# Projections ahead of the scores, sums copied ahead of an exponential, weight steps spread out

## The chip, the cores and the metric

The kernel runs on one NeuronCore of a Trainium2 chip. The metric is the device time of one execution in microseconds. The kernel before takes 480.7 us (median of 3 runs, 480.43 to 480.8). The engines are called by their names: TensorE (PE in the profile, its weight loads PEld), VectorE (DVE), ScalarE (ACT), GpSimd (POOL), and SyncE (SP), which only issues DMAs here; a q behind a name means what an engine's sequencer issues, as SPq.

## The reference, cut to what matters

A block of attention and a small linear layer, each followed by an added residual and a layer norm, on x of 2048 tokens by 128 features. Attention is causal with 16 heads of 8 features. Keys and values go through a latent space of 64, and the scores are divided by the root of 64:

```python
Q = (hidden_states @ Wq.T).reshape(b, t, h, d)
latent_k = hidden_states @ Wk_down.T
latent_v = hidden_states @ Wv_down.T
q_lat = jnp.einsum('bthd,hdl->bthl', Q, q_to_latent)
logits = jnp.einsum('bthl,bsl->bhts', q_lat, latent_k) / math.sqrt(l)
logits = jnp.where(causal[None, None], logits, jnp.float32(-1e+30))
attn = jax.nn.softmax(logits, axis=-1)
ctx_lat = jnp.einsum('bhts,bsl->bhtl', attn, latent_v)
heads = jnp.einsum('bhtl,hld->bthd', ctx_lat, v_up)
out = heads.reshape(b, t, h * d) @ Wout.T
```

The linear layer rounds its input and its weights to fp8 (e4m3, clipped at 448) ahead of an exact product, and adds a bias. The weights' rounding is what the code calls quantise_weights.

## The kernel before, in words

**Work units.** The 2048 queries are four chunks c of 512 (CW). A unit u is one head of one chunk, chunk after chunk, 64 units. A unit of chunk c has 4(c+1) tiles of 128 keys by 512 queries. The tiles of all units, 640, are numbered through as slots g; F[u] is the first slot of unit u. In slot g TensorE makes the transposed scores of tile g (score_tile, line 811, into one of three banks t_bank), and ScalarE their exponential (exp_tile, line 655). The values of a tile (value_tile and value_diagonal, line 818) follow LAG = 6 slots behind its score. The softmax needs each row's maximum ahead of the exponential, so a second pass of scores (max_tile, line 794, into four banks s_all) runs ahead of slot g, by up to 16 to 36 tiles (LEAD); VectorE reduces these (lines 1059, 1068, 1072) and negates the maximum (1078), GpSimd splits it into three bf16 parts (split_max, 479 to 485), TensorE turns them (turn_max, 864), and ScalarE copies them as three more rows of q into q_aug (copy_max, 672), so that the score matmul subtracts the maximum itself. These rows meet rows of ones in k_aug.

**Triplets.** Three heads share one bank o_bank of values and sums. When the last of the three is done, at slot SUMS_AT = F + 5, where F is the first slot of the next triplet, ScalarE copies the bank in slot F + 6 (copy_sums, 661 and 662, two instructions), and TensorE turns the copy in slot F + 9 (turn_sums, 872 and 874). The next triplet's first values may not start before the copy is done (begin_values waits for sums_copied). A chunk has six triplets, the last with a single head.

**Order.** Each engine's program is one loop over the slots, written out ahead of time, so the order on an engine is fixed. On ScalarE the exponential of the slot comes first, then copy_max, the copies of projections, copy_sums, and the rest. On TensorE the score comes first, then turned sums and other single products, then max tiles, then values. The three banks t_bank are handed out in that order (BANKS): a product claims the bank of the third entry before it, and waits until that one has been read (claim, line 749).

**The start.** Line 952 folds the key weights, line 958 the value weights. Projections n = 0 and 1 (q and k of chunk 0) are split into three bf16 parts by ScalarE (take_first 612, take_second 616) and VectorE (subtract_first 1019, subtract_second 1024). The parts of head 0 go directly from SBUF to q_aug and k_aug (direct_q 355, direct_k 628 and 396); all of them go to DRAM (store_part 445, 442, 397, 643) and come back for units 1 to 3, 4 to 7 and so on, with the rows repeated as the scores need them (load_rows 380, 383). Projections 2 and 3 follow at once; 4 to 7 are made in slots -2, -1, 1 and 3 (PROJECT_AT) and copied whole (copy_whole 624); the values of chunk c are projected in slots -3, 5, 7 and 9 (VALUES_AT, 774 and 620). Slots from START = -3 to -1 hold the maxes of units 0 to 2. GpSimd writes the ones rows of chunks 1 to 3 with twelve memsets (set_ones 462) in slots 5 to 49. VectorE rounds the weights in slot 40, nine instructions, each waiting for the one before (1041 to 1050).

Of the kernel before, what the change touches and what calls it, by code (L numbers as in the profile page):

```python
# [5 lines left out]
def postln_block_kernel(nc, x, xT, wqT, wk_down, wv_down, q2lT, v_upT, woutT, ffn_wT, ffn_bias, out):  # L6
# [59 lines left out]
    START = -3  # L66
# [31 lines left out]
    VALUE_SLOT = [F[u] + LAG + (max(j, 2 + j // 2) if h % 3 == 0 else j) for u, (c, h) in enumerate(UNITS) for j in range(SIZE[u])]  # L98
    DIAGONAL_AT = {VALUES_END[u] - DIAGONAL + 1 + n: (u, n) for u in range(NU) for n in range(DIAGONAL)}
# [8 lines left out]
    PROJECT_AT = {-2: 4, -1: 5, 1: 6, 3: 7}  # L108
    VALUES_AT = {-3: 0, 5: 1, 7: 2, 9: 3}
# [20 lines left out]
    WEIGHTS_AT = 40  # L130

    ONES_AT = {5 + 4 * n: (1 + n // 4, n % 4 * 4) for n in range(12)}
# [4 lines left out]
    BANKS = [("q", n) for n in range(EARLY)]  # L137
    BANK_T, BANK_PROJECT, BANK_V, BANK_M, BANK_S = {}, {n: n for n in range(EARLY)}, {}, {}, {}
    BANK_H, BANK_ATTEND, BANK_Y, BANK_F = {}, {}, {}, {}
    for g in SLOTS:  # L140
# [6 lines left out]
        if g in PROJECT_AT:  # L147
            BANK_PROJECT[PROJECT_AT[g]] = len(BANKS)
            BANKS.append(("p", PROJECT_AT[g]))
# [26 lines left out]
    with ExitStack() as ctx:  # L176
# [64 lines left out]
        s_bank = [s_all[:, n * CW:(n + 1) * CW] for n in range(S_RING)]  # L241

# [70 lines left out]
        rows_direct = sem("rows_direct")  # L313
        last_parts_stored = sem("last_parts_stored")
# [26 lines left out]

        @block.sync
        def _(sp):
# [8 lines left out]
            def direct_q(i):  # L352
                sp.wait_ge((first_part, second_part, third_part)[i], 1)
                rows = q_parts[0:D, 0, i, :].rearrange("d (o t) -> d o t", o=1)
                sp.dma_start(q_aug[i * PARTS * D:(i + 1) * PARTS * D, 0, :],
                             rows.broadcast_to([D, PARTS, CW])).then_inc(rows_direct, 16)
# [11 lines left out]
            def load_rows(n):  # L368
# [6 lines left out]
                sp.wait_ge(ones_ready, 1 + 4 * c)  # L375
# [6 lines left out]
                for i in range(PARTS):  # L382
                    sp.dma_start(k_aug[i * PARTS * D:(i + 1) * PARTS * D, c, h:h + k, :],
                                 k_dram[c, :, :, h:h + k, :].rearrange("d j h t -> (d j) (h t)")).then_inc(rows_loaded[(n - 1) % 4], 16)
# [5 lines left out]
            sp.wait_ge(rows_preset, 1)  # L390
            direct_q(0)
            direct_q(1)
            direct_q(2)
            sp.wait_ge(ones_ready, 1)
            sp.wait_ge(third_part, 2)
            sp.dma_start(k_aug[2 * PARTS * D:ROWS, 0, 0, :], k_parts[0:D, 0, :, :]).then_inc(rows_direct, 16)
# [3 lines left out]
            sp.dma_start(wout_sb[:], woutT).then_inc(tail_loaded, 16)  # L400
            sp.dma_start(bias_sb[:], ffn_bias.rearrange("(o e) -> o e", o=1).broadcast_to([BT, E])).then_inc(tail_loaded, 16)
            sp.dma_start(x_sb[:], x.rearrange("(b p) e -> p b e", p=BT)).then_inc(tail_loaded, 16)
            for g in SLOTS:
                if g == 6:
                    for i in range(PARTS):
                        store_part(2, i)
                        store_part(3, i)
                if g - 14 in PARTS_AT:
                    for i in range(PARTS):
                        store_part(PARTS_AT[g - 14], i)  # L410
# [14 lines left out]
        def _(pool):  # L425
# [23 lines left out]
            store_part(1, 0)  # L449
            store_part(0, 1)  # L450
            store_part(1, 1)
            pool.memset(v_head[:], 0.0).then_inc(values_preset, 1)
# [6 lines left out]

            def set_ones(n):  # L460
                c, h = ONES_AT[n]
# [773 lines left out]
```

## Time and profile before

| | |
|---|---|
| median of 3 runs | 480.7 us (480.43 to 480.8) |
| profiled execution | 479.41 us, its span 477.7 us |
| TensorE matmul busy | 436.7 us, 91% |
| ScalarE busy | 385.1 us, 81% |
| VectorE busy | 380.3 us, 80% |
| GpSimd busy | 185.6 us, 39% |
| chain that ended last | TensorE 69%, ScalarE 12%, VectorE 8%, issue 5% |

The busy times are shares of the span and say how full an engine is, not whether it is on the path. The chain of work that ended last is followed back from the last instruction; "issue" in it, and as a releaser of a wait, is time in which the engine waited for nothing that the profile could name. Stages differ here, so rows of single stretches say more than the shares of the whole. The span starts with the first instruction; the profiled execution's own time is 1.7 us longer.

### The profile page before, as it was taken

The numbers are of one execution on the slowest core, as the hardware profiler recorded it, in microseconds if no ns is written. First come the engines' busy times: TensorE is split into PE (matmuls) and PEld (weight loads), VectorE is DVE, ScalarE is ACT, GpSimd is POOL, SyncE is SP. The second block draws the span as 40 slices with busy tenths as digits, with TensorE's granted clock in tenths as the row PEclk, the third lists the DMA queues.
The fourth block names the chain that finished last, engine by engine and source line by source line (L and its number), as shares of the span: only waits on it lengthen the run. The fifth ranks groups of instructions, "written<-read, shape, count | busy, mean of one in ns | idle before, by whom it ended". The sixth has DMA issues, their size and how long they took to land.

```text
span 477.7 us, 25586 instructions
## 1 busy us (share of the span) xinstructions
PE 436.7 (91%) x10948; PEld 291.6 (61%) x10948; DVE 380.3 (80%) x836; ACT 385.1 (81%) x818; POOL 185.6 (39%) x517
## 2 busy tenths in 40 slices
PE   5499988999999989999999999999999999999971
PEld 1366755766676657566666665666666766767460
DVE  4466897789898898888989898889798998988007
ACT  3178877888988869898888887789898898989952
POOL 6247873666866222363522121124325211112101
PEclk9799999999999999999999999999999999999986
DMA  4482212130312200110100101000100000000000
GB/s 142 132 218 56 54 52 63 28 84 5 75 47 76 53 3 3 25 32 3 55 25 6 51 3 52 5 3 3 52 5 3 26 3 3 4 4 3 3 3 22
DMA packets 10576, 17.75 MB, mean 37 GB/s; under 512 B 1488, under 2 KB 7008, under 8 KB 10464
## 3 DMA queue, kind: packets, MB, share of 16 engines
q1 hardware_dynamic: 9776, 15.10, 11.7%
q8 instruction: 86, 1.41, 1.2%
q0 software_dynamic: 192, 0.52, 0.4%
q10 hardware_dynamic: 496, 0.51, 0.4%
q14 instruction: 26, 0.21, 0.2%
HBM read 11.78 MB, written 4.19 MB: 33 GB/s over the span
## 4 chain that ended last, share of the span: by engine, by line
PE 69%; ACT 12%; DVE 8%; issue 5%; POOL 2%; DMA 2%; SPq 1%; ACTq 1%; DVEq 0%; POOLq 0%
PE t_bank L811 21%; PE o_bank L818 20%; PE s_all L794 20%; ACT probs L655 8%; DVE tile_max L1059 4%; ACT q_aug L672 2%; PE t_bank L765 2%; PE t_bank L872 1%; PE t_bank L874 1%; PE t_bank L864 1%; PE t_bank L894 1%; POOL y L542 1%; DMA q2l_sb<-in_q2lT 1%; PE t_bank L883 1%; PE t_bank L774 1%
## 5 line engine op out<-in xcount | busy, mean ns | idle before, releaser
L655 ACT ACTIVATE probs<-t_bank 128x512 f32<-128x512 f32 (+3 forms) x640 | 317.2, 534 | 54.0 <-PE t_bank L811 38.5
L794 PE MATMUL s_all<-k_aug,q_aug 72*32 72x512 bf16 (+3 forms) x2560 | 239.3, 351 | 12.4 <-DMA k_aug<-k_parts 4.6
L811 PE MATMUL t_bank<-q_aug,k_aug 99*32 99x512 bf16 (+3 forms) x2560 | 245.0, 349 | 4.7 <-ACT q_aug L672 4.2
L1059 DVE TENSOR_REDUCE tile_max<-s_all 128x2 f32<-128x1024 f32 x192 | 228.4, 1218 | 25.5 <-PE s_all L794 23.1
L818 PE MATMUL o_bank<-probs,v_head 128*32 128x128 f32 x4352 | 228.0, 272 | 6.0 <-issue 5.0
L818 PEld LDWEIGHTS o_bank<-probs,v_head 128*32 128x32 f32 x4352 | 142.1, 110 | 60.5 <-issue 8.4
L794 PEld LDWEIGHTS s_all<-k_aug,q_aug 72*32 72x32 bf16 x2560 | 75.8, 96 | 48.4 <-DVE tile_max L1059 26.3
L1072 DVE CUSTOM_DVE_ANT_0 masked_scores<-s_all,mask 128x128 bf16<-128x128 f32 x192 | 86.0, 487 | 18.5 <-PE s_all L794 11.9
L811 PEld LDWEIGHTS t_bank<-q_aug,k_aug 99*32 99x32 bf16 x2560 | 76.8, 94 | 31.5 <-ACT q_aug L672 13.8
L479 POOL CAST max_parts<-neg_max 128x4 bf16<-128x4 f32 x64 | 12.4, 194 | 125.3 <-DVE neg_max L1078 125.2
L491 POOL TENSOR_SCALAR_AFFINE_SELECT probs<-probs 128x512 f32<-128x512 f32 x64 | 40.8, 638 | 45.3 <-ACT probs L655 28.3
L1068 DVE TENSOR_REDUCE tile_max<-s_all 128x1 f32<-128x128 f32 (+1 forms) x64 | 29.2, 484 | 17.5 <-PE s_all L798 16.6
L672 ACT ACTIVATE q_aug<-t_bank 3x512 bf16<-3x512 f32 x64 | 37.6, 587 | 2.6 <-PE t_bank L864 1.0
L525 POOL TENSOR_TENSOR heads_q<-turned,inverse 128x96 f32<-128x96 f32 (+1 forms) x23 | 7.8, 338 | 66.8 <-DVE inverse L1087 66.6
L864 PE MATMUL t_bank<-ident_b,max_parts 128*3 128x128 bf16 x256 | 25.0, 220 | 0.0
L864 PEld LDWEIGHTS t_bank<-ident_b,max_parts 128*3 128x3 bf16 x256 | 17.0, 85 | 9.9 <-issue 1.4
L1087 DVE RECIPROCAL inverse<-turned 128x12 f32<-128x12 f32 (+1 forms) x24 | 5.1, 211 | 21.1 <-ACT turned L668 21.1
L798 PE MATMUL s_all<-mask,ident_b 128*32 128x128 bf16 x256 | 19.0, 232 | 0.4 <-issue 0.4
L471 POOL COPY v_head<-v_all 128x32 f32<-128x32 f32 (+3 forms) x64 | 16.1, 252 | 0.0
L1072 DVE DVE_READ_ACCUMULATOR2_ANT tile_max<- 128x1 f32 x192 | 16.0, 83 | 0.0
L485 POOL TENSOR_TENSOR max_parts<-max_rest,max_parts 128x4 bf16<-128x4 f32 x64 | 13.3, 208 | 5.1
L481 POOL TENSOR_TENSOR max_rest<-neg_max,max_parts 128x4 f32<-128x4 f32 x64 | 13.2, 206 | 5.4
(116 smaller groups left out, 263.5 us busy)
## 6 DMA issues: line engine op xcount, KB each, us to landing
q_aug<-q_parts_dram SPq DMA_DIRECT2D x15, 288.0 KB
k_aug<-k_parts_dram SPq DMA_DIRECT2D x45, 96.0 KB
q_parts_dram<-q_parts SPq DMA_DIRECT2D x10, 128.0 KB, 2.6
k_parts_dram<-k_parts SPq DMA_DIRECT2D x9, 128.0 KB, 3.3
xT_sb<-in_xT SPq DMA_DIRECT2D x3, 256.0 KB, 3.5
out<-z SPq DMA_DIRECT2D x3, 256.0 KB, 4.0
xT_sb<-in_xT ACTq DMA_DIRECT2D x1, 256.0 KB, 3.2
q_parts_dram<-q_parts POOLq DMA_DIRECT2D x2, 128.0 KB, 2.5
```

The costliest lines, as they stand in the source:

```text
L471: pool.tensor_copy(v_head[:, s, 0:n, b * D:(b + 1) * D], v_all[:, 0:n, h * D:(h + 1) * D]).then_inc(v_ready, 1)
L491: pool.affine_select(out=d, in_=d, compare_op=ALU.is_ge, fill=0.0, base=0, pattern=[[0, BC], [1, BT]], channel_multiplier=-1).then_inc(mas ...
L655: act.activation(probs[:, p + o:p + CW], t_bank[BANK_T[g] % T_RING][:, o:CW], ACT.Exp).then_inc(t_exped, 1)
L672: act.activation(q_aug[MAX_ROW:MAXED, u % Q_RING, :], t_bank[BANK_M[u] % T_RING][TURN_ROW:TURN_ROW + PARTS, :], ACT.Copy).then_inc(max_cop ...
L794: mm = pe.matmul(s_bank[i % S_RING][m:m + COL, 0:w], q_aug[0:ROWS, u % Q_RING, r * BT + m:r * BT + m + COL], keys, start=True, stop=c > 0)
L798: mm = pe.matmul(s_bank[i % S_RING][m:m + COL, w - BT:w], ident_b[:, m:m + COL], mask[:, CW - BT:], start=False, stop=True)
L811: mm = pe.matmul(bank[m:m + COL, o:CW], k_aug[0:MAXED, j // BC, h, j % BC * BT + m:j % BC * BT + m + COL], q_aug[0:MAXED, u % Q_RING, o:CW ...
L818: return pe.matmul(to, v_head[:, v_slot(UNITS[u][1]), g - F[u], :], probs[:, p:p + BT], start=start, stop=stop)
L864: mm = pe.matmul(bank[TURN_ROW:TURN_ROW + PARTS, r * BT:(r + 1) * BT], max_parts[:, u % M_RING, r, 0:PARTS], ident_b[:], start=True, stop= ...
L1059: dve.tensor_reduce(tile_max[:, u % M_RING, r:r + 2, cc], scores, AX.X, ALU.max).then_inc(s_reduced, 1)
L1068: dve.tensor_reduce(tile_max[:, u % M_RING, r, c:c + 1], s_bank[i % S_RING][:, 0:w], AX.X, ALU.max).then_inc(s_reduced, 1)
L1072: dve.tensor_tensor_reduce(masked_scores[:, r % 2, 0:w], s_bank[i % S_RING][:, 0:w], mask[:, CW - w:], 1.0, -3.0e38, ALU.add, ALU.max, til ...
```

## The change

All eight projections are made ahead of the first slot, with project_bank naming a bank for each; their copies and splits follow at once on ScalarE and VectorE. The loop starts at slot -2, with the maxes of units 0 and 1 ahead of slot 0. The values of chunks 0 to 3 are projected in slots -2, -1, 5 and 9. Unit 0's maximum is split by VectorE. The direct k loads go out from SyncE (two) and GpSimd (one), two of the k reloads of units 1 to 3 from ScalarE. The twelve memsets become three DMA copies of the ones rows of chunk 0 (slots 22, 80, 180), and the loads for the tail move to slot 20 of SyncE's program. On ScalarE copy_sums comes ahead of the slot's exponential. The first values of a triplet come one slot later, at slot F + 9, and where they are doubled up three slots carry two tiles instead of two slots; in chunk 0 the diagonal steps of a triplet's first head move with them. The nine weight steps stand in slots 40, 44, ... 72.

```diff
-    START = -3
+    START = -2
...
-    VALUE_SLOT = [F[u] + LAG + (max(j, 2 + j // 2) if h % 3 == 0 else j) for u, (c, h) in enumerate(UNITS) for j in range(SIZE[u])]
-    DIAGONAL_AT = {VALUES_END[u] - DIAGONAL + 1 + n: (u, n) for u in range(NU) for n in range(DIAGONAL)}
+    VALUE_SLOT = [F[u] + LAG + (max(j, 3 + j // 2) if h % 3 == 0 else j) for u, (c, h) in enumerate(UNITS) for j in range(SIZE[u])]
+    DIAGONAL_SLOT = [[VALUES_END[u] - 1 + n // 2 if c == 0 and h % 3 == 0
+                      else VALUES_END[u] - DIAGONAL + 1 + n for n in range(DIAGONAL)] for u, (c, h) in enumerate(UNITS)]
...
-    PROJECT_AT = {-2: 4, -1: 5, 1: 6, 3: 7}
-    VALUES_AT = {-3: 0, 5: 1, 7: 2, 9: 3}
+    VALUES_AT = {-2: 0, -1: 1, 5: 2, 9: 3}
+    ONES_AT = {22: 1, 80: 2, 180: 3}
+    TAIL_AT = 20
...
-    WEIGHTS_AT = 40
-    ONES_AT = {5 + 4 * n: (1 + n // 4, n % 4 * 4) for n in range(12)}
+    WEIGHTS_AT = {40 + 4 * n: n for n in range(9)}
...
-    BANKS = [("q", n) for n in range(EARLY)]
+    BANKS = [("w", 0), ("w", 1), ("q", 2)]
...
+        project_bank = [t_bank[0], t_bank[1], t_bank[2], o_bank, t_bank[0], t_bank[1], s_bank[2], s_bank[3]]
...
             direct_q(2)
...
+            direct_k(0)
+            direct_k(2)
             sp.dma_start(q_dram[0, 2, :, :, :].rearrange("d h t -> h d t"), q_parts[:, 0, 2, :]).then_inc(last_parts_stored, 16)
+            sp.dma_start(k_dram[0, :, 2, :, :].rearrange("d h t -> h d t"), k_parts[:, 0, 2, :]).then_inc(last_parts_stored, 16)
...
+                if g in ONES_AT:
+                    c = ONES_AT[g]
+                    sp.dma_start(k_aug[ROWS:MAXED, c, :, :], k_aug[ROWS:MAXED, 0, :, :]).then_inc(ones_copied[c], 16)
+                if g == TAIL_AT:
...
+            pool.wait_ge(third_part, 2)
+            pool.dma_start(*direct_k_rows(1)).then_inc(rows_direct_pool, 16)
...
+            def load_k_rows(i):
+                act.wait_ge(k_stored[0], STORED[0])
+                act.wait_ge(last_parts_stored, 32)
+                act.wait_ge(ones_ready, 1)
+                act.dma_start(*k_rows(1, i)).then_inc(rows_loaded[0], 16)
...
             take_first(2)
             take_first(3)
+            copy_whole(4)
+            take_second(2)
+            take_second(3)
+            copy_whole(5)
+            copy_whole(6)
+            copy_whole(7)
+            load_k_rows(1)
+            load_k_rows(2)
...
             for g in SLOTS:
+                if g in COPY_SUMS_AT:
+                    copy_sums(COPY_SUMS_AT[g])
                 if 0 <= g < NT:
                     exp_tile(g)
...
-                if g in COPY_SUMS_AT:
-                    copy_sums(COPY_SUMS_AT[g])
...
+                elif i >= 2:
+                    pe.wait_ge(whole_copied, i + 1)
...
-            project(2)
-            project(3)
+            for n in range(2, 2 * NC):
+                project(n)
...
+            subtract_first(2)
+            subtract_first(3)
+            subtract_second(2)
+            subtract_second(3)
...
                 if g == START:
-                    subtract_first(2)
-                    subtract_first(3)
-                if g == 3:
-                    subtract_second(2)
-                    subtract_second(3)
-                if g == WEIGHTS_AT:
-                    quantise_weights()
+                    split_first_max()
+                if g in WEIGHTS_AT:
+                    quantise_weights(WEIGHTS_AT[g])
```

## Rows read from the trace of the kernel before

**Rows 1.** Busy by stretch: PE, PEld, DVE, ACT, POOL (instructions); clock, DMA, GB/s.

```profile
41.00:58.00 17.00, 16.62 (x524) 12.13 (x519) 12.69 (x34) 15.08 (x39) 14.85 (x45) 1.00 0.28 74
...
300.00:455.00 155.00, 151.53 (x3815) 101.34 (x3805) 125.27 (x228) 136.79 (x274) 39.16 (x110) 1.00 0.03 9
```

**Rows 2.** Waits of TensorE, 90 to 455 us: total us, times, longest.

```profile
PE o_bank L818 <- issue: 4.7, 13, 0.5
```

**Rows 3.** Timeline, boundary in chunk 3: start us, us, engine, line, operation.

```profile
395.57 0.60 ACT L655 ACTIVATE probs<-t_bank 128x512 f32<-128x512 f32 x1
...
395.83 0.23 PE L794 MATMUL s_all<-k_aug,q_aug 72*32 72x128 bf16 x4
396.07 0.25 ACT L661 ACTIVATE more_sums<-o_bank 32x128 f32<-32x128 f32 x1
...
396.38 1.75 ACT L655 ACTIVATE probs<-t_bank 128x512 f32<-128x512 f32 x3
...
396.58 0.64 PE L818 MATMUL o_bank<-probs,v_head 128*32 128x128 f32 x16 [0.52 <-issue]
...
397.23 0.43 PE L872 MATMUL t_bank<-ident_f,sums 128*32 128x128 f32 x8
```

**Rows 4.** Timeline of the start.

```profile
13.97 0.63 ACTq L643 DMA_DIRECT2D k_parts_dram<-k_parts  x1
...
16.45 0.80 SPq L380 DMA_DIRECT2D q_aug<-q_parts_dram  x1
...
17.11 1.89 PE L774 MATMUL t_bank<-wvh_sb,xT_sb 128*32 128x128 f32 x32
17.29 2.13 SPq L383 DMA_DIRECT2D k_aug<-k_parts_dram  x3
...
21.79 0.24 PE L794 MATMUL s_all<-k_aug,q_aug 72*32 72x128 bf16 x4 [2.78 <-DMA k_aug<-k_parts_dram]
...
22.89 1.92 PE L765 MATMUL t_bank<-xT_sb,wqT_sb 128*32 128x512 f32 x8
...
27.69 0.97 ACT L655 ACTIVATE probs<-t_bank 128x512 f32<-128x512 f32 x2
```

**Rows 5.** Chain of waits, slot 16's exponential: start us, us, what.

```profile
43.38 0.58 ACT probs L655
```

**Rows 6.** Timeline of ScalarE in chunk 0.

```profile
45.42 0.25 ACT L661 ACTIVATE more_sums<-o_bank 32x128 f32<-32x128 f32 x1
...
49.06 0.99 ACT L655 ACTIVATE probs<-t_bank 128x512 f32<-128x512 f32 x2 [0.43 <-PE t_bank L811]
...
53.22 0.25 ACT L661 ACTIVATE more_sums<-o_bank 32x128 f32<-32x128 f32 x1
...
61.04 0.25 ACT L661 ACTIVATE more_sums<-o_bank 32x128 f32<-32x128 f32 x1
...
70.75 0.25 ACT L661 ACTIVATE more_sums<-o_bank 32x128 f32<-32x128 f32 x1
```

**Rows 7.** Timeline of VectorE, first and last of the nine weight steps.

```profile
59.56 0.22 DVE L1041 TENSOR_SCALAR w_t<-wf_sb 128x128 f32<-128x128 f32 x1
...
63.55 0.29 DVE L1050 TENSOR_TENSOR w_q<-w_t,w 128x128 bf16<-128x128 f32 x1
```

**Rows 8.** Busy time of TensorE by stretch, then granted clock.

```profile
11.20:15.60 4.40, 0.00 (x0) 0.98 0.56 145
...
21.70:24.60 2.90, 2.81 (x41) 0.59 0.81 189
```

**Rows 9.** Instructions of line 628: duration in ns, min/median/max.

```profile
L628 ACTq DMA_DIRECT2D k_aug<-k_parts x2: 697/1106/1515, 11.7 to 13.2; - x2
```

**Rows 10.** Timeline of TensorE, values of a chunk at full rate.

```profile
32.42 1.08 PE L774 MATMUL t_bank<-wvh_sb,xT_sb 128*32 128x128 f32 x32
```

**Rows 11.** The page's costliest groups, VectorE's reduction in chunk 0.

```profile
L1068 DVE TENSOR_REDUCE tile_max<-s_all 128x1 f32<-128x128 f32 (+1 forms) x64 | 29.2, 484 | 17.5 <-PE s_all L798 16.6
```

**Rows 12.** Timeline at a triplet's boundary in chunk 2.

```profile
220.82 0.65 PE L818 MATMUL o_bank<-probs,v_head 128*32 128x128 f32 x16 [0.36 <-issue]
```

More of the change, by code:

```diff
@@ L313, in postln_block_kernel @@
         rows_direct = sem("rows_direct")
+        rows_direct_pool = sem("rows_direct_pool")
+        ones_copied = [sem(f"ones_copied{c}") for c in range(NC)]
         last_parts_stored = sem("last_parts_stored")
@@ L340, in tiles_of, with direct_q_rows, direct_k_rows, k_rows @@
             return slice(c * CW, (c + 1) * CW)
+        def direct_q_rows(i):
+            rows = q_parts[0:D, 0, i, :].rearrange("d (o t) -> d o t", o=1)
+            return q_aug[i * PARTS * D:(i + 1) * PARTS * D, 0, :], rows.broadcast_to([D, PARTS, CW])
+        def direct_k_rows(i):
+            return k_aug[i * PARTS * D:(i + 1) * PARTS * D, 0, 0, :], k_parts[0:D, 0, :, :]
+        def k_rows(n, i):
+            u, k = LOADS[n]
+            c, h = UNITS[u]
+            return (k_aug[i * PARTS * D:(i + 1) * PARTS * D, c, h:h + k, :],
+                    k_dram[c, :, :, h:h + k, :].rearrange("d j h t -> (d j) (h t)"))
         @block.sync
@@ L562, in _ @@
                         mask_unit(u)
-                    if SPLIT_AT[u] == g:
+                    if u and SPLIT_AT[u] == g:
                         split_max(u)
@@ L762, in project @@
                 pe.wait_ge(xT_loaded[c], 16)
-                bank = claim(BANK_PROJECT[n])
+                if n in (4, 5):
+                    pe.wait_ge(rest_ready, n - 3)
+                bank = project_bank[n]
                 for m in range(0, BT, COL):
@@ L807, in score_tile @@
                     pe.wait_ge(max_copied, u + 1)
+                    if h == 0 and c > 0:
+                        pe.wait_ge(ones_copied[c], 16)
                 o = max(j - BC * c, 0) * BT
@@ L833, in begin_values @@
                     pe.wait_ge(sums_copied, 2 * n)
+                if u == 0:
+                    pe.wait_ge(rest_ready, EARLY)
             def value_tile(g):
@@ L993, in _ @@
                         value_tile(i)
-                if g in DIAGONAL_AT:
-                    value_diagonal(*DIAGONAL_AT[g])
+                for u in range(NU):
+                    for step in range(DIAGONAL):
+                        if DIAGONAL_SLOT[u][step] == g:
+                            value_diagonal(u, step)
             pe.wait_ge(heads_scaled, len(TRIPLETS))
@@ new lines, in quantise_weights @@
+            def quantise_weights(step):
+                if step == 0:
+                    dve.wait_ge(tail_loaded, 64)
+                    ins = dve.tensor_scalar(w_t[:, 0, :], wf_sb[:], 448.0, -448.0, ALU.min, ALU.max)
+                else:
+                    dve.wait_ge(weights_ready, step)
+                if step == 1:
+                    ins = dve.tensor_scalar(w_t[:, 1, :], wf_sb[:], 240.0, -240.0, ALU.min, ALU.max)
+                if step == 2:
+                    ins = dve.tensor_scalar(w8[:, 0, :], w_t[:, 1, :], 1.0, None, ALU.mult, saturate=False)
+                if step == 3:
+                    ins = dve.tensor_scalar(w8[:, 1, :], w_t[:, 0, :], 0.5, None, ALU.mult, saturate=False)
+                if step == 4:
+                    ins = dve.tensor_tensor(w_t[:, 2, :], w_t[:, 0, :], w_t[:, 0, :], ALU.mult)
+                if step == 5:
+                    ins = dve.tensor_scalar(w_t[:, 2, :], w_t[:, 2, :], 128.0 ** 2, None, ALU.is_ge)
+                if step == 6:
+                    ins = dve.scalar_tensor_tensor(out=w_t[:, 1, :], in0=w8[:, 1, :], scalar=2.0, in1=w8[:, 0, :],
+                                                   op0=ALU.mult, op1=ALU.subtract)
+                if step == 7:
+                    ins = dve.tensor_tensor(w_t[:, 1, :], w_t[:, 1, :], w_t[:, 2, :], ALU.mult)
+                if step == 8:
+                    ins = dve.tensor_tensor(w_q[:], w_t[:, 1, :], w8[:, 0, :], ALU.add)
+                ins.then_inc(weights_ready, 1)
```

87 lines of the change are left out of this document (29 added, 58 removed).

## The prediction, made from these rows

> **What bounds the kernel now.** I read the busy time by stretch first. Between 300 and 455 us TensorE is busy 98% of the time, ScalarE 88%, VectorE 81% [rows 1]: the late chunks run at TensorE's pace, and idle time of TensorE there is time of the kernel. The stretch 41 to 58 us is different: TensorE 98%, ScalarE 89%, GpSimd 87%, VectorE 75%, four engines that wait for each other in a chunk of short units. Then the list of waits of TensorE behind 90 us: its largest entry is the value matmuls, 4.7 us in 13 stalls [rows 2]; the reader should see that the releaser is "issue", which here stands for the copies of the triplet's sums that end just before it [rows 3].
>
> Next the start, read from the timeline. The first exponential begins at 27.69 us [rows 4], and that of slot 16 at 43.38 [rows 5]: 15.7 us for 16 slots. Later in chunk 0, 12 slots (from one copy of sums to the next) take 53.22 - 45.42 = 7.80 us [rows 6], so 16 would take 10.4. The start therefore holds two reserves: what lies ahead of 27.69, and 5.3 us of slowness in the first 16 slots. The period from 61.04 to 70.75 takes 9.71, 1.9 more than its neighbour [rows 6]; VectorE's nine weight steps run in it from 59.56 to 63.84 without a break [rows 7].
>
> The sum is made against the profiled execution: span 477.7 us, its time 479.41, that is 1.3 us under the median of 480.7. Differences are carried over to the median unchanged.
>
> **The start.** Before: the last store of the parts is issued at 13.97 on ScalarE's queue; the reload of units 1 to 3 begins at 16.45 on SyncE, which needs 0.80 us for q and 2.13 for the three k pieces; units' maxes begin at 21.79, about 2.4 us behind the last issue [rows 4]. From there to the first exponential 5.9 us pass, in which TensorE makes unit 1's maxes (1.1, up to the start of projection 4 at 22.89), projection 4 (1.9, at a granted clock of 0.59, half rate for most of it [rows 4, 8]), unit 0's turned maxes, unit 2's maxes and projection 5, whose ScalarE copy also precedes the exponential.
>
> After: all projections come ahead of the first maxes. TensorE was idle from 11.2 to 15.6 [rows 8], and ScalarE and VectorE had little to do there, so the four moved projections (about 1 us each at full rate, like a chunk's values [rows 10]), four copies of 0.6 (as a full exponential [rows 3]) and VectorE's four subtractions fit in before about 15.5. If that cover were gone, unit 0's maxes would be late by the excess, but they have until unit 1's rows land. Of the three direct k loads GpSimd issues one; the other two and the last two stores follow each other on SyncE at about 0.65 an issue, so that the last store is issued some 0.3 us sooner than at 13.97, and the reload begins at about 16.1. Two of its k issues go out from ScalarE beside SyncE. ScalarE stands in that queue until about 17.5; behind it wait the copies of values 0 and of unit 0's maxes, which need the split at about 18, so nothing is late.
>
> How much the second queue saves is bounded from both sides. The earlier case of two queues at once is ScalarE's two direct loads, where one issue took 1.5 us and the other 0.7 while SyncE issued too [rows 9]. Fully serial, the reload still takes 3 us of issuing and lands at 21.4; fully parallel it takes 1.4 and lands at about 20.0. I take 20.4, nearer the parallel end, because only one of the two issues was slow. The Trainium skill, "DMA: Bandwidth & Descriptors", section "Issuing engines are not separate DMA queues", says that issuing from several engines saves only the sequencers' time, since all transfers share the same 16 engines; by that rule alone the landing would be the parallel 20.0, and the slow 1.5 us issue in the trace does not wholly agree with it.
>
> From landing at 20.4: unit 1's maxes 1.1, the values of chunk 1 that now stand in slot -1 (32 matmuls, 1.89 at half rate [rows 4], 1.08 at full rate [rows 10]; TensorE has idled again before, as it had ahead of 21.79, so I take half rate), then the first score beside the 0.6 copy of those values. First exponential at 20.4 + 1.1 + 1.9 + 0.6 = 24.0, 3.7 us earlier.
>
> The first 16 slots: 10.4 at the regular pace, and two value projections (slots 5 and 9) at 1.0 each: 12.4. The lead of the maxes now starts at 8 tiles instead of 12, so 8 more tiles than slots are reduced in here, 8 x 0.48 = 3.9 us of VectorE [rows 11], against about a quarter of 10.4, or 2.6, that it idles at the regular pace [rows 1] and the 2.0 that the projections add: covered, at nothing; without that cover 1.6 us. Slot 16 comes at 36.4, **7.0 us earlier**. Bounds: 4.1 (landing at 21.7, slots in 14) and 8.4 (20.0, full rate, slots in 12.2).
>
> The moved tail loads and the copies of the ones rows stand in SyncE's queue behind the loads for slot 16 and are wanted at slot 40 and slot 64; at 0.65 us a slot that is over 10 us for work of a few. At nothing.
>
> **Chunk 0 behind slot 16.** The weight steps spread over slots 40 to 72 sit in VectorE's idle quarter. They cost 1.9 now [rows 6]; the steps of 0.7 to 1.0 us may still hold TensorE at the four-deep ring of score banks, so I put 0.4 against it: **1.5 gained** (0.8 to 1.9). The twelve memsets of ones leave GpSimd, which was nearly full [rows 1]; but ScalarE is the next to bound, with 0.43 idle in a period of 7.80 [rows 6]. Over four periods that is 1.7 at most, and nothing at least; I take **0.6**.
>
> **The triplets' boundary.** In chunk 3, at the boundary of rows 3: ScalarE is free at 395.57; it runs the exponential of slot F+6 (F is the first slot of the new triplet), from 396.07 the two copies, and from 396.38 the exponentials of F+7 on. TensorE has nothing left from 395.89 (the start of the 128-wide max at 395.83 and its 0.06), waits for the sums until 396.58, makes four double value pieces (0.44) and a score, and starts turning the sums at 397.23.
>
> After: the copies come first, so exponential F+6 starts at 395.88 and ends at 396.48; F+7 starts at 396.38 as before and ends at 396.98, because ScalarE's work up to there is the same. The first values are no longer in F+8. TensorE's next work is score F+9, which takes the bank of t that exponential F+6 frees (three banks): 396.53. Then turning the sums, which takes the bank that exponential F+7 frees: 397.03. TensorE idles 395.89 to 396.53 and, after the score's 0.22, 396.75 to 397.03: 0.92 us, against 0.69 before. The wait changes its name from sums to exponentials and the work that filled part of it has moved behind it. Cost 0.23 per boundary; chunk 2's stall is of the same kind and shorter [rows 12], so I use 0.23 there too. With 9 stalled boundaries in chunks 2 and 3 (the 13 of rows 2 less four short ones of chunk 1), **2.1 lost**. In chunk 1 and 0 the exponentials of F+6 and F+7 are the short diagonal ones, which free the banks sooner: nothing. Bounds: all 4.7 of rows 2 gained, or 0.5 lost at each of the 9, 4.5.
>
> **Sum.** 7.0 + 1.5 + 0.6 - 2.1 = 7.0 us. 479.41 - 7.0 = 472.4 profiled, 480.7 - 7.0 = **473.7** median.
>
> **Rivals.**
> *The boundary stall simply goes.* For it: the list of waits names it, and the two copies now end at 395.97, half a microsecond sooner; against it the three-bank ring above. It gives the 4.7 instead of the -2.1: 473.7 - 6.8 = 466.9.
>
> *The start gives half.* The reload lands as late as before, because issues on two queues slow each other as one of ScalarE's did, and the first 16 slots take 14 us since VectorE alone has 24 tiles x 0.48 = 11.5 us of reductions there [rows 11], with little lead. Start 4.1, weights 0.8, chunk 0 nothing, boundary -2.1: 2.8 us, 477.9. Against it: ScalarE and TensorE lose real work from this stretch.
>
> *Slower: bunched values.* At each of the 23 boundaries the copies (0.31) and an exponential (0.6) could come to stand wholly ahead of TensorE, with three double slots behind, when VectorE starves and falls behind in turn. Up to 0.9 each; from 9.1 / 23 = 0.40 each it eats the whole gain. At 0.6 each, 13.8 - 9.1 = 4.7 slower: 485.4. Against it: half of the boundaries have short exponentials, and VectorE idles 19% behind 300 us [rows 1].
>
> **Chances.** Forecast 0.50 (own range 471 to 476.5), stall goes 0.20, half the start 0.20, bunched values 0.06, and 0.04 that these cancel to no change. Range 466.5 to 478.5: it leaves out the slower case, no change, and the lower half of the second case, 0.18 to 0.2 in all. A difference of 0.2%, about 1 us, is what a measurement of this kernel can tell from none. Faster 0.90, same 0.04, slower 0.06.
>
> **What would show it.** Right: the first exponential at about 24.0 and that of slot 16 at about 36.4; nine weight steps apart, with periods of 12 slots near 7.6 everywhere in chunk 0; at chunk 3's boundaries no value matmul that waits, but a score and the turning of sums that wait for exponentials, 0.9 us in all. Wrong: a first exponential behind 26; boundaries in which TensorE runs through; periods in chunk 0 still at 7.8, which would say that GpSimd's relief was worth nothing.

## The result, and the profile after

The changed kernel takes 476.47 us (median of 12 runs, 474.94 to 479.18) where the kernel before takes 480.61 (12 runs, 477.91 to 482.2). The ratio is 0.993, with an interval of 0.9908 to 0.9951: 3.4 us faster, between 2.4 and 4.4 (the two medians lie 4.1 apart), where 7.0 were forecast. The profiled execution took 476.1 us, its span 474.3.

The start first. The timeline of the changed kernel (start us, us, engine, line, operation; in brackets the idle time ahead and what ended it) answers [rows 4]:

```profile
13.71 1.04 PE L789 MATMUL s_all<-xT_sb,wkh_sb 128*32 128x512 f32 x8
15.66 0.24 PE L821 MATMUL s_all<-k_aug,q_aug 72*32 72x128 bf16 x4 [0.92 <-DMA k_aug<-k_parts]
...
16.39 0.98 ACTq L652 DMA_DIRECT2D k_aug<-k_parts_dram  x2
16.45 0.81 SPq L399 DMA_DIRECT2D q_aug<-q_parts_dram  x1
17.31 1.29 SPq L403 DMA_DIRECT2D k_aug<-k_parts_dram  x1
...
21.75 0.24 PE L821 MATMUL s_all<-k_aug,q_aug 72*32 72x128 bf16 x4 [2.46 <-DMA k_aug<-k_parts_dram]
...
22.59 1.92 PE L798 MATMUL t_bank<-wvh_sb,xT_sb 128*32 128x128 f32 x32
...
25.09 0.97 ACT L683 ACTIVATE probs<-t_bank 128x512 f32<-128x512 f32 x2
```

All eight projections are done before 15.66, as foreseen, and the maxes of unit 0 start when they did before. The reload's last issue ends at 18.6 instead of 19.4, but unit 1's maxes start at 21.75, as before (21.79). The first exponential is at 25.09, 2.6 us earlier; 24.0 was forecast. In the profiles of the experiments with this start, unit 1's maxes begin between 20.62 and 21.79 and the first exponential between 23.18 and 25.75, so the profiled execution is near the late end. Part of that spread is TensorE's clock: from unit 1's maxes to the first exponential it takes 3.34 us here, at a granted clock of 0.62, and 2.41 in the run with the ones copied late, at 1.00. Slot 16's exponential is at 38.59, 4.79 us earlier than the 43.38 of [rows 5]; 36.4 was forecast.

Then chunk 0. ScalarE's copies of the sums at slots 18, 30, 42, 54 and 66 of the changed kernel, to be held against 45.42, 53.22, 61.04 and 70.75 in [rows 6] and the next one of the kernel before, which is the first line here:

```profile
79.32 0.25 ACT L661 ACTIVATE more_sums<-o_bank 32x128 f32<-32x128 f32 x1
```

```profile
39.47 0.25 ACT L689 ACTIVATE more_sums<-o_bank 32x128 f32<-32x128 f32 x1
...
50.38 0.27 ACT L689 ACTIVATE more_sums<-o_bank 32x128 f32<-32x128 f32 x1
...
59.11 0.27 ACT L689 ACTIVATE more_sums<-o_bank 32x128 f32<-32x128 f32 x1
...
67.23 0.27 ACT L689 ACTIVATE more_sums<-o_bank 32x128 f32<-32x128 f32 x1
...
75.37 0.27 ACT L689 ACTIVATE more_sums<-o_bank 32x128 f32<-32x128 f32 x1
```

At slot 18 the changed kernel is 5.95 us ahead. Then its first period takes 10.91 us, where the one before took 7.80, and half of the lead is gone. The period with the weight steps (9.71 before) is now one of 8.12. What happened in the 10.91 us is in TensorE's timeline, and in the busy times of the stretches around it (us, then busy time and instructions of PE, PEld, DVE, ACT, POOL, then granted clock, DMA share, GB/s):

```profile
47.03 0.29 PE L821 MATMUL s_all<-k_aug,q_aug 72*32 72x256 bf16 x3
49.11 0.28 PE L821 MATMUL s_all<-k_aug,q_aug 72*32 72x256 bf16 x1 [1.79 <-issue]
```

```profile
44.00:47.30 3.30, 3.24 (x99) 2.29 (x99) 2.89 (x9) 2.89 (x8) 2.31 (x8) 1.00 1.03 303
47.30:49.10 1.80, 0.02 (x3) 0.00 (x0) 0.04 (x1) 0.51 (x2) 1.05 (x6) 1.00 0.50 155
49.10:53.00 3.90, 3.89 (x77) 2.45 (x81) 2.12 (x5) 3.12 (x9) 1.47 (x6) 0.59 0.22 61
```

TensorE stands for 1.79 us between the third and the fourth of the four matmuls of one tile of maxes, where the code has no wait: no semaphore can be meant. Just before, the 16 DMA engines are full (share 1.03) with the load of x (1 MB), which the change had moved here, and the copy of the ones rows (432 KB), which it had put in the place of memsets:

```profile
41.06 0.83 SPq L431 DMA_DIRECT2D x_sb<-in_x  x1
41.94 2.13 SPq L427 DMA_DIRECT2D k_aug<-k_aug  x1
```

After the stall the granted clock is 0.59 until 53.0, a mean between its two levels of 1.2 and 2.4 GHz, and the matmuls take longer on top.

Last the boundaries. The waits of TensorE behind 90 us (total us, times, longest) have lost the 4.7 us of [rows 2], and have this in its place:

```profile
PE t_bank L840 <- ACT probs L683: 4.0, 12, 0.5
```

From slot 66's copy to the end of the span it is 398.9 us, against 398.4 before.

### The profile page after: what moved, and what is told of

Read it like the earlier page. It is cut to its first block, busy times and chain, and to the rows that moved or that the text cites. A ratio compares the mean times of both kernels' runs of the same rounds, so it can differ in the third digit from the quotient of the medians.

```text
span 474.3 us, 25575 instructions
## 1 busy us (share of the span) xinstructions
PE 435.3 (92%) x10948; PEld 289.1 (61%) x10948; DVE 380.7 (80%) x840; ACT 384.1 (81%) x818; POOL 174.9 (37%) x502
## 4 chain that ended last, share of the span: by engine, by line
PE 72%; ACT 11%; DVE 7%; issue 4%; DMA 2%; POOL 2%; SPq 1%; ACTq 0%; DVEq 0%; POOLq 0%
PE o_bank L847 22%; PE t_bank L840 22%; PE s_all L821 21%; ACT probs L683 6%; DVE tile_max L1099 4%; ACT q_aug L700 3%; PE t_bank L903 2%; PE t_bank L895 1%; DMA k_aug<-k_parts_dram 1%; PE t_bank L905 1%; ACT more_sums L689 1%; PE t_bank L789 1%; PE t_bank L798 1%; PE t_bank L925 1%; DMA q2l_sb<-in_q2lT 1%
## 5 line engine op out<-in xcount | busy, mean ns | idle before, releaser
L683 ACT ACTIVATE probs<-t_bank 128x512 f32<-128x512 f32 (+3 forms) x640 | 314.1, 534 | 55.5 <-PE t_bank L840 42.8
L847 PE MATMUL o_bank<-probs,v_head 128*32 128x128 f32 x4352 | 224.2, 272 | 1.1 <-POOL probs L515 1.1
L847 PEld LDWEIGHTS o_bank<-probs,v_head 128*32 128x32 f32 x4352 | 143.6, 110 | 52.8 <-POOL probs L515 1.8
```

The lines of the kernel that those rows point to most:

```text
L683: act.activation(probs[:, p + o:p + CW], t_bank[BANK_T[g] % T_RING][:, o:CW], ACT.Exp).then_inc(t_exped, 1)
L847: return pe.matmul(to, v_head[:, v_slot(UNITS[u][1]), g - F[u], :], probs[:, p:p + BT], start=start, stop=stop)
```

## The experiments

Each is timed against the kernel before on the same chip, and the chip is not the same for all; so ratios can be compared between experiments, medians less so. 0.001 is 0.48 us. Words in parentheses in an edit stand for code that is left out.

**Where the tail loads stand** (changed kernel, then one edit each).

```diff
-    ONES_AT = {22: 1, 80: 2, 180: 3}
+    ONES_AT = {44: 1, 80: 2, 180: 3}
```

> The changed kernel, with the first copy of the ones rows at slot 44 instead of slot 22; the tail loads stay at slot 20. In the changed kernel the 12 slots from slot 18's copy of the sums to slot 30's take 10.9 us, where its neighbours take 8.1 to 8.7; TensorE stands for 1.79 us in the middle of a tile of maxes, with nothing to wait for, and one packet of the queue that carries the instructions comes 7.3 us behind the one before, instead of about 4. Theory: the tail loads and the copy together fill the 16 DMA engines from 43 to 48 us, and TensorE's instructions come late behind them. Then, with the copy away from there, the period falls to 8 to 9 us and the kernel takes 473.5 to 475 us (1.5 to 3 less). Rival: the period is long because fewer maxes have been made ahead and VectorE is late; then it stays at 10.5 to 11 and the time at 476.2 to 476.7.

Ratio 0.9946 (0.9922 to 0.9969), median 476.11: no gain. The period stays long, 37.91 to 49.40, with the same stall:

```profile
48.14 0.28 PE L821 MATMUL s_all<-k_aug,q_aug 72*32 72x256 bf16 x1 [2.38 <-issue]
```

So the copy of the ones isn't needed for the stall. That the period doesn't fall is what the rival "few maxes ahead" forecast, but a wait for VectorE is not what stands in this row.

```diff
             for n in range(1, 4):
                 load_rows(n)
+            (the three tail loads)
...
-                if g == TAIL_AT:
-                    (the three tail loads)
```

> The changed kernel, with the three tail loads (output weights, bias, x) back behind the first row loads, as in the kernel before; the copy of the ones rows stays at slot 22. By the theory that full DMA engines hold up TensorE's instructions, the copy alone fills them for about 2 us, which delays the packet by less than TensorE has in stock: the period from slot 18's copy of sums to slot 30's falls to 8 to 9 us, 473.5 to 475 us. The tail loads then run beside the first slots, as before, at no cost. Rival, few maxes ahead: the period stays at 10.5 to 11, and the time at 476.2 to 476.7. A third: the copy alone is enough to hold up the packet; then this kernel keeps the long period and the one with the late copy loses it.

Ratio 0.9912 (0.9888 to 0.9936), median 475.0: inconclusive as a time against 0.993, but the stall moved with the load. Slot 18 to 30 is 9.42 us now, and TensorE stands earlier instead; slot 18's copy is at 40.16, where the kernel with the late ones had it at 37.91:

```profile
29.41 0.24 PE L839 MATMUL t_bank<-q_aug,k_aug 99*32 99x128 bf16 x4 [1.59 <-issue]
34.71 0.33 PE L894 MATMUL t_bank<-ident_b,max_parts 128*3 128x128 bf16 x3 [1.03 <-issue]
```

"At no cost", in the expectation, was wrong.

```diff
+    X_AT = {60: 0, 110: 1, 200: 2, 360: 3}
...
-                    sp.dma_start(x_sb[:], x.rearrange("(b p) e -> p b e", p=BT)).then_inc(tail_loaded, 16)
+                if g in X_AT:
+                    c = X_AT[g]
+                    sp.dma_start(x_sb[:, c * BC:(c + 1) * BC], ...).then_inc(x_loaded[c], 16)
 (and the readers of x wait for x_loaded)
```

> The changed kernel, with the load of x in four pieces of 512 rows, one for each chunk, at slots 60, 110, 200 and 360, each with a semaphore of its own; the output weights and the bias stay at slot 20, the first copy of the ones rows at slot 22. Theory: it is the load of x that holds up TensorE's instructions, whatever lies beside it. Its move to slot 20 left the long period there whether or not the copy of the ones came with it, and put at the start it made slot 18 come 2.2 us later. Then the 12 slots from slot 18's copy of sums to slot 30's fall from 10.9 us to 9.4 (what is left with the copy of the ones alone) or below, TensorE has no stall of over 1 us without a releaser in chunk 0, and the time is 473.5 to 475 us, 1.5 to 3 below the changed kernel. Rival: any load of this size costs as much wherever it lies, in pieces too: 476 to 476.7.

Ratio 0.9883 (0.9858 to 0.9908), median 474.75: 0.0047 below the changed kernel, 2.3 us. The longest stall without a releaser in chunk 0 is 0.19 us; slot 18 to 30 takes 9.30 us instead of 10.91, and slot 30 to 42 8.03 instead of 8.73, which is 2.3 us too. The load of x, whole and at slot 20, cost these 2.3 us.

> The kernel before, with the load of x alone in four pieces at slots 60, 110, 200 and 360. It asks whether the slow first 16 slots of the kernel before (15.7 us from the first exponential to that of slot 16) held the cost of this load, which the prediction counted under the start. Theory: yes, they become 1.5 to 2.5 us shorter and the kernel takes 477.5 to 479. Rival: they were slow because projections stood between them, and TensorE shows only 0.4 us of waiting without a releaser in that stretch; then the time stays at 479.6 to 480.6.

The same edit on the kernel before: ratio 0.9998 (0.998 to 1.0015). The theory fell. There the load ran from 28 to 34 us, TensorE was busy 5.50 of these 6.00 us, and its two stalls there, 0.5 and 0.3 us, end with ScalarE. Two without a releaser follow, 0.38 us at 34.53 and 0.30 at 38.71, and they are gone with x in pieces; but the time doesn't change. So this load cost nothing that can be measured where it stood, and moving it made it cost.

```diff
 changed kernel with x in pieces, and:
+                if g == 300:
+                    sp.dma_start(xT_sb[:].rearrange("p (b e) -> p b e", e=E), x.rearrange("(b p) e -> p b e", p=BT)).then_inc(x_again_loaded, 16)
```

> The changed kernel with x in four pieces, and the whole of x (1 MB) loaded once more at slot 300, in chunk 2, into a tile that is no longer read; nothing waits for it. If a load of this size holds up TensorE's instructions wherever it lies, there is one new stall of TensorE without a releaser of 1.5 to 2.5 us within 8 us of its issue, a packet of the instruction queue comes 6 to 8 us behind the one before, and the time is 476 to 477.5 us, against 474.75 without it. Rival: in a late chunk TensorE's instructions last longer, as its tiles are larger and the queues empty: 474.5 to 475.

Ratio 0.989 (0.987 to 0.9911), median 475.09 against 474.75: no cost that can be measured. What tells the two places apart is in the trace's queues. One carries packets of instructions (packets, MB, share of the 16 engines):

```profile
q8 instruction: 86, 1.41, 1.3%
```

86 packets of 16 KB for 21,896 matmuls and weight loads of TensorE (10,948 each) make 255 to a packet, which reads as TensorE's own program arriving. The times of its packets at the stalls of over 1 us, read to 0.1 us, and how many instructions TensorE had run (all that the trace has of it, its sequencer's and weight loads included):

| kernel | packet at | since the one before | TensorE goes on at | instructions run |
|---|---|---|---|---|
| changed | 46.7 | 7.3 | 49.11, 2.4 later | 1,729 |
| ones late | 45.5 | 7.6 | 48.14, 2.6 | 1,729 |
| values early | 45.2 | 6.9 | 48.04, 2.8 | 1,729 |
| tail early, first stall | 26.3 | 9.6 | 29.41, 3.1 | 705 |
| tail early, second | 32.3 | 6.0 | 34.71, 2.4 | 961 |
| start alone | 32.7 | 5.7 | 35.53, 2.8 | 961 |
| three edits | 55.7 | 7.4 | 58.49, 2.8 | 2,241 |
| turned earlier | 54.8 | 7.7 | 57.55, 2.7 | 2,241 |
| extra load, chunk 2 | 234.1 | 7.6 | no stall | 11,201 at 236.62, 2.5 later |

The gap between packets doesn't tell a stall by itself: the changed kernel has some 20 gaps as long as these, mostly in later chunks, and one such stall. The last column does. Its numbers lie a multiple of 256 apart, and so do those of all 22 stalls without a releaser of over 0.18 us that the 16 traces have in chunk 0 (24 to 86 us), at different times and in front of different products. So TensorE stands where one packet's worth of instructions ends and the next begins. Two stretches of the changed kernel, ahead of the stall and in a regular gap, and one across the extra load (us, then busy time and count of PE and PEld):

```profile
39.40:46.70 7.30, 6.52 (x210) 4.78 (x204) 5.28 (x14) 5.98 (x17) 4.02 (x16) 1.00 0.85 236
...
55.10:58.60 3.50, 3.50 (x125) 2.60 (x118) 3.16 (x10) 3.23 (x8) 2.73 (x11) 1.00 0.04 12
```

```profile
226.50:234.10 7.60, 7.60 (x198) 5.00 (x192) 7.13 (x16) 7.00 (x14) 5.36 (x13) 1.00 0.74 208
```

Regularly TensorE runs about one packet's worth between two packets (243 here), and a packet starts 0.6 us (median of the 16 traces) after TensorE has come to such a place. In the changed kernel's stall it started 3.76 us after it, with 414 instructions run since the packet before, and TensorE ran dry 0.6 us on. In chunk 2 the packet came 2.93 us after such a place and 390 had been run, but tiles are larger there and TensorE needed 2.5 us more to the next place. Taking packets and places in order, none of some 1,360 places in the traces is passed less than 2.18 us after its packet's start. So the packet in chunk 2 was in time, if barely, and those of the stalls were not. (One of the 22, of 0.31 us, ends 4.96 us after its packet; this one is left unexplained.) That full DMA engines make the packets late is what the loads show: the stall moved with x, went with x in pieces, and (below) came and went with a whole copy of the ones. No run delayed a packet alone.

The Trainium skill, "Advanced Engine Details and Errata", section "ISA Cache", says that the instruction cache has lines of 16 KB, 256 instructions each, and only two of them; it gives its size as 32 KB and, for TensorE, as 128 KB. The trace agrees with the 256 and with two lines; with 128 KB, eight such lines, it doesn't agree, as TensorE ran dry some 430 instructions after the start of the last packet. The Trainium skill's page "DMA: Bandwidth & Descriptors", section "Issuing engines are not separate DMA queues", has the transfers that ScalarE, SyncE and GpSimd start on the same 16 engines. That the instruction packets, which the profile lists among the same queues, come late behind x agrees with it.

**The boundary, taken apart.**

```diff
 kernel before, and:
+                if g in COPY_SUMS_AT:
+                    copy_sums(COPY_SUMS_AT[g])
                 if 0 <= g < NT:
                     exp_tile(g)
...
-                if g in COPY_SUMS_AT:
-                    copy_sums(COPY_SUMS_AT[g])
 for the second run also the new VALUE_SLOT and DIAGONAL_SLOT
```

> The kernel before, with the copies of a triplet's sums ahead of the slot's exponential, and the values left in their slots. The full boundary part made the kernel before 1 us slower, and the values put back into their early slots made the changed kernel 3.5 us faster; if these add, the copies alone are worth 2.5 us: 477 to 478. By the prediction's three-bank ring the wait would pass to the exponentials wherever the values stand: 480 to 481.

> The kernel before, with the boundary part of the change alone: the copies of a triplet's sums ahead of the slot's exponential, the first values one slot later, the diagonal values' slots with them. By the prediction's step (the wait passes from the sums to the exponentials in the ring of three banks, 0.23 us worse at each of 9 boundaries) it is 0 to 2 us slower than the kernel before: 480.6 to 482.7. Rival, the stall simply goes: 4 to 5 us faster, 476. From the changed kernel's trace, where the stretch behind chunk 0 takes 0.5 us longer than before, I expect 480.6 to 481.5.

The copies alone: ratio 0.9938 (0.9915 to 0.9961), median 476.8, 3.0 us faster. With the values a slot later too: 1.0019 (0.9997 to 1.0041), 480.59, 0.9 us slower or no change. So the delay of the first values gives back all that the copies bring, and perhaps a little more. Behind slot 66's copy the profiles show it apart from chunk 0: to the end of the span it is 397.1 to 398.4 us in the four with the old boundary, 394.5 to 396.0 in the five with the copies ahead and the values where they were, and 398.8 to 399.8 in the seven with both moved.

```diff
 changed kernel, and:
-    VALUE_SLOT = [F[u] + LAG + (max(j, 3 + j // 2) if ...
+    VALUE_SLOT = [F[u] + LAG + (max(j, 2 + j // 2) if ...
 and the diagonal slots of the kernel before
```

> The changed kernel, with the first values of a triplet back in the slots of the kernel before (and the diagonal values in theirs); the copies of the sums stay ahead of the exponential. Theory from the trace: the values then stand where TensorE now waits for the exponentials of slots F+6 and F+7 (4.0 us in 12 stalls), and the copies of the sums are done by then, so that 2 to 4 us go: 472.5 to 474.5 us. Rival: TensorE reaches the values before the copies, and waits for the sums again as in the kernel before; or the wait only moves one slot on: 476 to 477 us.

Ratio 0.9857 (0.9831 to 0.9883), median 472.53: 3.5 us below the changed kernel. A boundary of chunk 3, first in the changed kernel and then with the values early:

```profile
392.83 0.40 PE L840 MATMUL t_bank<-q_aug,k_aug 99*32 99x512 bf16 x4
392.98 0.25 ACT L690 ACTIVATE sums<-o_bank 128x128 f32<-128x128 f32 x1
393.06 0.23 PE L821 MATMUL s_all<-k_aug,q_aug 72*32 72x128 bf16 x4
...
393.76 0.40 PE L840 MATMUL t_bank<-q_aug,k_aug 99*32 99x512 bf16 x4 [0.47 <-ACT probs L683]
394.24 0.43 PE L903 MATMUL t_bank<-ident_f,sums 128*32 128x128 f32 x8
```

```profile
389.13 0.25 ACT L689 ACTIVATE sums<-o_bank 128x128 f32<-128x128 f32 x1
389.21 0.23 PE L820 MATMUL s_all<-k_aug,q_aug 72*32 72x128 bf16 x4
389.28 2.01 ACT L682 ACTIVATE probs<-t_bank 128x512 f32<-128x512 f32 x4
389.48 0.64 PE L846 MATMUL o_bank<-probs,v_head 128*32 128x128 f32 x16
389.91 0.43 PE L839 MATMUL t_bank<-q_aug,k_aug 99*32 99x512 bf16 x4
```

In the first TensorE runs out of work behind the 128-wide max, until an exponential frees a bank. In the second the copies are done by 389.38, and the four double value pieces at 389.48 fill the time for which the score would wait.

**The weight steps.**

```diff
-    WEIGHTS_AT = 40
+    WEIGHTS_AT = {40 + 4 * n: n for n in range(9)}
```

> The kernel before, with the nine steps on the weights spread over slots 40 to 72, as in the change, and nothing else. The prediction's term is 1.5 us gained (0.8 to 1.9): 478.1 to 479.3 us if the kernel before takes 480, with the period from 61.04 to 70.75 falling from 9.7 to about 8.2. Rival: the steps cost the same wherever they stand, since VectorE's tiles of maxes come later by each of them: no difference, 479.6 to 480.6.

On the kernel before: ratio 0.9943 (0.9921 to 0.9965), median 477.5: 2.3 to 2.7 us, more than predicted; the period falls from 9.71 to 8.40. The 9.71 of the prediction was a mild case: in the three other profiles with the old start and the steps bunched, the same period takes 10.95, 10.98 and 11.23. All four have one wait for VectorE's maxes in it, of 1.45 to 1.59 us. In the profile of [rows 6] the granted clock stays at 1.00 after it; in that of the kernel before with x in pieces it is 0.50 from 62.9 to 65.5, the lower of its two levels.

> The changed kernel with x in four pieces, and the nine weight steps bunched at slot 40 as before. Against the run with the pieces and the spread steps (ratio 0.9883) this gives the weights' term in the changed kernel. By the prediction it is 1.5 us, a ratio of 0.9915; by the gain on the kernel before, 2.5 us, 0.9935. Rival: with GpSimd relieved of the memsets, the bunched steps hold TensorE no longer (8.31 us for their period with the start alone, against 9.71 before), and only 0 to 0.7 us are lost: 0.9883 to 0.990.

Bunched again in the changed kernel with x in pieces: 0.9881 (0.9859 to 0.9904), the same as spread (0.9883). Inside the change the spread is worth nothing that can be measured.

**The start alone** (the changed kernel with boundary, weights and tail loads put back).

> The changed kernel without its boundary part (copies, values and diagonals as before), without the spread of the weight steps (all nine at slot 40), and with the tail loads where they were before: what is left is the start, and the copies of the ones rows by DMA. The prediction's terms for these are 7.0 and 0.6 us: 472 to 473.5. From the whole (4.1 faster) less the weights alone (2.7) and the loads' stall, and with the boundary's loss given back, the start is worth about 4.5: 475 to 476.

Ratio 0.9889 (0.9864 to 0.9915), median 474.47: 5.3 us faster, between the two expectations. Its TensorE also loses 1.33 and 0.36 us to stalls without a releaser at 35.53 and 29.87, where x is loaded again. With these 1.7 added it comes to the 7.0 that were put down for the start, but that is a sum, not a run, and it holds more than the start's own stretch: part of it is the shorter period of the weight steps. The bunched steps cost little here: this period, 58.16 to 66.47, takes 8.31 us, and TensorE's wait for VectorE's maxes in it is 0.2 us instead of 1.6. So most of what the spread gains on the kernel before, this start gains by itself. Whether GpSimd's relief or the new order of the maxes does it was not separated.

**Together, and the turns of the maxes.**

> The changed kernel with three edits at once: the first values of a triplet in the slots of the kernel before, x in four pieces at slots 60, 110, 200 and 360, and the first copy of the ones rows at slot 44. If the gains of the early values (about 3.5 us) and of the loads (2 to 3 us) add, 469.5 to 471 us. If the load in pieces only moves its cost to later chunks, 472 to 473, as with the early values alone.

Ratio 0.9792 (0.9758 to 0.9825), median 471.21: the gains add (0.9810 if they do so exactly). A stall of 2.32 us came back behind the whole copy of the ones at slot 44.

> The changed kernel with the first values early and x in four pieces, as in the run of the three edits together, and each copy of the ones rows (432 KB) in four pieces of 4 heads, 8 slots apart from slots 24, 80 and 180. In the run with the three edits the copy at slot 44, whole, was followed by a stall of TensorE of 2.32 us without a releaser. Theory: in pieces it is too short to delay TensorE's instructions: no such stall of over 0.5 us is left in chunk 0, the periods of 12 slots are 8.0 to 8.2, and the time is 467.5 to 469.5 us. Rival: the stall comes from what stands there in any case (row loads and stores of the parts); then it stays, and the time is 470 to 471.5.

With that copy in four pieces (4 heads each) the stall is gone, 0.32 us at most, but the time is no lower: 0.9808 (0.9784 to 0.9831), median 471.15. Slot 18 to 30 still takes 9.38 us, so neither x nor the copy is what remains there.

```diff
 the three edits together, and:
-            TURN_AT[min(S_LAST_AT[u] + 9, F[u] - 1)] = u
+            TURN_AT[min(S_LAST_AT[u] + 9, max(F[u] - 2, SPLIT_AT[u] + 1))] = u
```

> The run of the three edits together, with the maxes of units 1, 3, 4 and 5 turned two slots ahead of the unit's first score instead of one (units 16 and 17 likewise; unit 2's are split too late for it). In the changed kernel ScalarE waits 0.50 to 0.56 us for the first score of units 2 to 6 and 0.26 to 0.56 at two more, since turn, copy of the maxes and score follow each other without a gap. Theory: that chain is what makes the first 30 slots slow, so that four to six of these waits go, 2 to 3 us in all, and slot 18's copy of sums comes 14.0 us or less behind the first exponential (14.4 to 14.8 now): ratio to the kernel before 0.974 to 0.976, against 0.979 without the edit. Rival: TensorE then stands for the split of the maxes instead, or VectorE with its two lots of maxes for three slots sets the pace: 0.978 to 0.981.

Ratio 0.9781 (0.9745 to 0.9816), median 468.93: not to be told from the three edits without it. In the trace the waits of TensorE between 22 and 75 us for the copied maxes fall by half, first without the edit and then with it:

```profile
PE t_bank L844 <- ACT q_aug L704: 2.9, 8, 0.7
```

```profile
PE s_all L825 <- issue: 2.6, 1, 2.6
PE t_bank L844 <- ACT q_aug L704: 1.4, 5, 0.6
```

and slot 18's copy comes 13.76 us behind the first exponential instead of 14.82. So the chain is there in the trace and is worth about 1 us in these two profiles, not 2 to 3; a stall of 2.6 us, again behind the copy of the ones, lies in the one with the edit. The versions with the values early and x in pieces beat the kernel before by some 2% and the changed kernel by 1.2 to 1.5%.

## Why the prediction was half right

The direction and the range held; the forecast of 473.7 was 2.8 us under the median. The two profiles give the gain by stretch. Up to slot 16 it is 4.79 us, where 7.0 were put down. From there to slot 66's copy 0.84 is lost, where 2.1 were to be gained. Behind it 0.55 is lost, where 2.1 were to be. That leaves 3.40. Two steps failed most, the tail loads and the start, by more than 2 us each. Term by term:

- **The tail loads, "at nothing": 2.3 lost.** The argument was that their data isn't wanted before slot 40, which is so. It asked when the load has to land, not what its transfer delays meanwhile. Whole and at slot 20, x cost 2.3 us, by the run with x in pieces; in the kernel before it cost nothing that can be measured.
- **The weight steps, 1.5 gained: the period fell by as much (9.71 to 8.12), but not by the spread.** Bunched again in the changed kernel it takes 8.38, and the time is the same (0.9881 against 0.9883). The start, or the memsets gone with it, had removed the same wait of TensorE for VectorE [rows 6, 7], which can be paid for only once. On the kernel before alone the term was too small (2.3 to 2.7), as it was read from the mildest of four profiles.
- **GpSimd's relief, 0.6: not seen.** With the start alone, where the memsets are gone and the boundary is the old one, slot 30 to 42 takes 7.82 us, as in [rows 6]. With the new boundary the undisturbed periods of chunk 0 are 8.0 to 8.1. The prediction forecast 7.6 everywhere and named 7.8 as the sign that the relief was worth nothing.
- **The boundary, -2.1: the mechanism held, the size was about half.** The wait did pass from the sums to the exponentials in the three-bank ring. Two stalls of 0.64 and 0.28 us were foreseen; there is one, of 0.47 us, and the turning of the sums waits for nothing. Alone the part measured 0.9 us slower, within an interval that touches zero; the stretches behind slot 66 differ by about 1 us and don't overlap. In chunk 0, put at nothing, it costs about 0.2 us a period (8.03 against 7.80 in the run of the boundary alone). It also held two steps of opposite sign, 3.0 us gained by the copies and 3.9 lost by the values; the rival "the stall simply goes" would have come nearer with the values left where they were.
- **The start, 7.0: 4.8 in its own stretch.** In the eight profiles with this start, x not loaded in it and the turns as they were, slot 16's exponential is at 36.97 to 39.48, in the mean 38.5; in the five with the old start it is at 42.06 to 43.38, in the mean 42.8. None has it at 36.4. The landing was put at 20.4 and was 20.6 to 21.8: in the changed kernel's profile the second queue saved 0.8 us of issuing and nothing of the landing. The step from there to the first exponential, at half rate, was put at 3.6 and took 3.34. The first 16 slots took 13.5 us (25.09 to 38.59), not 12.4: up to slot 28 ScalarE waits 0.26 to 0.56 us at the first exponential of a unit, since with the maxes only 8 tiles ahead a unit's turn, copy and first score follow each other. "Covered, at nothing" looked only at VectorE; its price without cover was put at 1.6, and turning earlier gave 1.1 of it back. That the start alone, with its stalls added, comes to 7.0 is luck.

The second rival, half the start, came nearest in its time (477.9), and its start of 4.1 is nearer to what was measured than 7.0. Its reason for the slow slots, VectorE, isn't seen: between 25 and 39 us VectorE itself waits 3.5 us for TensorE's maxes. What keeps slot 18 to 30 at 9.3 us without any such stall, against 7.80 before, stays open; fewer maxes ahead fits, and no run tested it by itself.

## What to carry to other kernels

A transfer that nothing waits for need not be free: here, while it filled the DMA engines, TensorE's instructions came late. A row "<- issue" in the middle of a group of matmuls without a wait is the place to look. Split a large load to the stretch in which it is needed, or leave it where TensorE is slow anyway. When two parts of a change remove the same wait, count it once; and when one part holds two moves, price each by itself, as the two here had opposite signs.

## What the runs showed that was not expected

A 1 MB load, whole, goes with 1.7 to 2.6 us in which TensorE stands in chunk 0 (1.79; 2.38; 1.83; 1.59 and 1.03; 1.33 and 0.36), with 0.38 and 0.30 where TensorE starts slowly (28 to 34 us in the kernel before), and with nothing at 229 us in chunk 2. A copy of 432 KB did it too, 2.32 and 2.6 us, when it was issued at slot 44, but not at slot 22 once x was gone (0.19). What decides is not the size alone but whether TensorE comes to the end of a packet's worth of instructions, 256, less than some 2.2 to 3 us after the next packet has started; the places of the stalls, a multiple of 256 apart, show this.
